# A graph attention layer on eight cores: the first sixteen adjacency tiles loaded one by one, the first p table in other PSUM banks, and another order of the tail

## The chip, the cores and the metric

The kernel runs on 8 cores of one Trainium2 chip, four on each die. Each core works out 1024 of the 8192 output rows and needs nothing from the others. The metric is the device time of the slowest core in microseconds; a profile is of one execution and is shown for its slowest core unless another is named.

## The reference

One graph attention layer over N = 8192 nodes with D = 128 features and a 0/1 adjacency matrix of int32:

```python
Wh = h @ W_w.T
si = Wh @ a1
sj = Wh @ a2
e = si[:, None] + sj[None, :]
e = jnp.where(e >= 0, e, NEG_SLOPE * e)          # NEG_SLOPE = 0.2
e_masked = jnp.where(adj == 0, FILL_VAL, e)
alpha = jax.nn.softmax(e_masked, axis=1)
agg = alpha @ Wh
elu = jnp.where(agg > 0, agg, jnp.expm1(agg))
return _layer_norm(h + elu, gamma, beta)
```

## The kernel before

**Tiles.** The nodes that a row attends to are cut into 64 tiles of 128. For tile t a core loads the adjacency block `adj_sb` (128 x 1024 int32, 0.5 MB), and VectorE makes the weights `wgt` (128 x 1024) from it in one instruction (L600): the larger of a table value p and a column value `g_cols`, masked by the adjacency bits. TensorE then does eight products (L293), one for each block of 128 output rows, into the accumulator `acc`; the right operand is the x tile scaled by `q_cols` (ScalarE, L459), with a column for the denominator. In the trace each product has two records, so a tile has 16.

**The p table** is exp of -0.8 times `rise`, and lies in PSUM. `rise` (the tile `agg`, L583) is the row scores si plus the largest column score so far, cut off at zero. A spread (L288) writes si over all partitions into `p_one`, in two halves; ScalarE copies each half to `si_sb` (L494), VectorE makes `rise` from it, and ScalarE writes the table (L418). The largest column score grows as more x is seen, so there are three stages, tiles 0 to 15, 16 to 39 and 40 to 63, with a table and a set of factors each; the tables alternate between the PSUM tensors `p_one`, `p_two`, `p_one`. Ahead of a stage all x groups up to its end have been scored (L554, 4 tiles to a group), and ScalarE scales the accumulator to the new maximum (L453).

**Loads.** SyncE issues every load on one queue, in the order that `loads_of` writes out: the small `aw_sb`, four x groups of 258 KB, then pairs of adjacency tiles (1 MB each, 128 packets of 8 KB) with the other x groups between them as `X_AT` says. There are 20 tile buffers; the load of tile t from 20 on waits until VectorE has used tile t-20. The last 12 tiles come in two parts: first the left parts of all twelve (640 columns, blocks 0 to 4), then the right parts (384 columns). TensorE does the left parts of tiles 52 to 57, and then waits for the weights of **all twelve** left parts before it works through blocks 0 to 4 of the last six tiles, a block at a time (`end_block`). The right parts follow in the same way.

**The tail.** The eight blocks are finished in parts k = 0 to 3 of 3, 2, 2 and 1 blocks: sums out of PSUM (L466), transpose (L347), copy (L473), product with W (L359), exp and relu (L481, L487), and on VectorE reciprocals (`invert`, L626 and L629), ELU and x (L635, L644), statistics (L652 to L663), `centre` (L669) and `scale` (L679), for which GpSimd makes the power -0.5 (L744). Each part has its store.

The order on each engine is written out by hand; every engine does its instructions in that order.

```python
pe.wait_ge(end_ready, ENDS)
for b in range(3):
    end_block(b)
```

Of the kernel before, what the change touches and what calls it, by code (L numbers as in the profile page):

```python
# [14 lines left out]
P = 128  # L15
# [16 lines left out]
BY_BLOCK = 6  # L32
SPANS = [(0, 5), (5, OWN)]
AHEAD = 4

STAGES = [(0, 16), (16, 40), (40, NT)]

XB = 4
GROUPS = [(t, XB) for t in range(0, NT, XB)]
FIRST_GROUPS = STAGES[0][1] // XB  # L40
X_AT = {1: 4, 3: 5, 5: 6, 7: 7, 9: 8, 10: 9, 14: 10, 18: 11, 22: 12, 26: 13, 30: 14, 34: 15}
MAX_AT = {10: 1, 34: 2}


def loads_of():

    order = [f"x{n}" for n in range(FIRST_GROUPS)] + ["a0"]
    for t in range(2, NT - ENDS, 2):
        for before in (t - 1, t):
            if before in X_AT:  # L50
                order.append(f"x{X_AT[before]}")
        order.append(f"a{t}")
        if t == 4:
            order.append("tail")
    for c in range(len(SPANS)):
        order += [f"{'bc'[c]}{t}" for t in range(NT - ENDS, NT)]
    return order
# [15 lines left out]
def gat_kernel(nc, x_flat, adj_t, a_and_w, w_t_and_rows, out):  # L73

    ctx = ExitStack()
    with ctx:  # L76
# [6 lines left out]
        def sem(name):  # L83
            return ctx.enter_context(nc.semaphore(name))
# [37 lines left out]
        rise = agg[:, :, :].rearrange("p b k -> p (b k)")  # L122
        v1_row, v2_row = (work[:, n, :] for n in range(2))
        v_ps = p_two[:, 0:2 * D]
        wide_ps = p_two[:, 0:2 * D]
        wt_sb = wgb_sb[:, 0:D]
        gamma_sb, beta_sb = (wide_sb[:, n, :] for n in range(2))

        def max_ps_of(s):

            return (p_two, p_two, p_one)[s][:, 512:512 + P]


        turn_ps = [(p_two, p_two, p_one, p_two)[k][:, 0:512] for k in range(len(PARTS))]
        proj_ps = [(p_two, p_two, p_one, p_two)[k][:, 512:1024] for k in range(len(PARTS))]

        w_loaded = sem("w_loaded")
        x_loaded = [sem(f"x_loaded{n}") for n in range(len(GROUPS))]
# [1 line left out]
        rows_wide = sem("rows_wide")  # L140
        rows_ready = sem("rows_ready")
        adj_loaded = [sem(f"adj_loaded{k}") for k in range(BUFS // 2)]
        early_loaded = [sem(f'early_loaded{k}') for k in range(ENDS)]
        late_loaded = [sem(f'late_loaded{k}') for k in range(ENDS)]
        consts_ready = sem("consts_ready")
# [71 lines left out]
        def halves(h):  # L217

            return slice(h * HALF, (h + 1) * HALF)
# [3 lines left out]
        @block.sync  # L223
        def _(sp):
            def load_x(n):
                first, count = GROUPS[n]
                rows = x_flat[first * P * DB:(first + count) * P * DB].rearrange("(p c) -> p c", p=P)
                sp.dma_start(x_sb[:, first:first + count, :].rearrange("p b k -> p (b k)"), rows).then_inc(  # L228
                    x_loaded[n], 16)

            def load_adj(t):
                if t >= BUFS:

                    sp.wait_ge(e_ready, t + 1 - BUFS + 1)
                sp.dma_start(adj_sb[:, t % BUFS:t % BUFS + 2, :].rearrange("p a r -> p (a r)"),  # L235
                             adj_t[t // 2, :, :, :].rearrange("p a r -> p (a r)")).then_inc(
                    adj_loaded[t % BUFS // 2], 16)

            def load_end(t, c):

                if c == 0:

                    sp.wait_ge(e_ready, t - BUFS + 1)
                sp.dma_start(adj_sb[:, t % BUFS, span(c)], adj_t[t // 2, :, t % 2, span(c)]).then_inc(end_sem(t, c), 16)

            def load_tail():
                sp.dma_start(wgb_sb[:, :], w_t_and_rows).then_inc(tail_loaded, 16)  # L247

            def store(k):
                b0, b1 = PARTS[k]  # L250

                sp.wait_ge(out_ready, b1)
                rows = out[b0 * P:b1 * P, :].rearrange("(b p) k -> p b k", p=P)
                sp.dma_start(rows, work[:, b0:b1, :]).then_inc(out_stored, 16)

            sp.dma_start(aw_sb[:, :], a_and_w).then_inc(w_loaded, 16)
            for load in loads_of():
                if load == "tail":
                    load_tail()
                elif load[0] == "x":  # L260
                    load_x(int(load[1:]))
                elif load[0] in "bc":
                    load_end(int(load[1:]), "bc".index(load[0]))
                else:
                    load_adj(int(load[1:]))
            for k in range(len(PARTS)):
                store(k)

            sp.wait_ge(out_stored, 16 * len(PARTS))

        @block.tensor
        def _(pe):
# [54 lines left out]
            def end_block(b, n0=0, n1=BY_BLOCK):  # L327
                for n in range(n0, n1):
                    mm = product(NT - BY_BLOCK + n, b)
                if n1 == BY_BLOCK:  # L330
                    mm.then_inc(block_done, 1)
# [46 lines left out]
            for t in range(NT - ENDS):  # L378
                if t - 1 in MAX_AT:
                    column_max(MAX_AT[t - 1])  # L380
                if t == 8:
                    widen_rows()
                tile(t)

# [18 lines left out]
            pe.wait_ge(end_ready, 2 * ENDS)  # L403
            end_block(5)
            end_block(6)
            end_block(7, 0, 4)
            turn(2)
            end_block(7, 4, BY_BLOCK)
            turn(3)
            project(2)  # L410
            project(3)

        @block.scalar
        def _(act):
            def p_half(s, h):

                act.wait_ge(rise_ready, 2 * s + h + 1)
                nc.scalar.activation((p_one, p_two)[s % 2][:, halves(h)], rise[:, halves(h)], ACT.Exp,  # L418
                                     scale=SLOPE - 1.0).then_inc(p_ready, 1)

            def factors(s):
# [12 lines left out]
            def join(s):  # L434
                t0, t1 = STAGES[s]
                t0 = max(t0, OWN)

                act.wait_ge(q_ready, s + 1)
                nc.scalar.copy(x_sb[:, t0:t1, D:DB],
                               q_cols[:, t0:t1].rearrange("p (b o) -> p b o", o=1)).then_inc(q_joined, 1)  # L440
# [21 lines left out]
            def take_sums(k):  # L462
                b0, b1 = PARTS[k]

                act.wait_ge(block_done, b1)
                nc.scalar.copy(sums[:, b0:b1, :].rearrange("p b k -> p (b k)"),  # L466
                               acc[:, k, 0:(b1 - b0) * DB]).then_inc(sums_taken, 1)
# [21 lines left out]

            act.wait_ge(v_done, 1)  # L490
            nc.scalar.copy(work[:, 0:2, :].rearrange("p n k -> p (n k)"), v_ps).then_inc(v_ready, 1)  # L491
            for h in range(2):
                act.wait_ge(si_wide, h + 1)
                nc.scalar.copy(si_sb[:, halves(h)], p_one[:, halves(h)]).then_inc(si_kept, 1)  # L494

            p_half(0, 0)
            factors(0)
            join_own()
            scale_tile(0)
            p_half(0, 1)  # L500
            join(0)
            for t in range(1, STAGES[0][1]):
                scale_tile(t)
            act.wait_ge(rows_wide, 1)
# [20 lines left out]
            exponential(1)  # L525
            positive(1)
            take_sums(2)
            take_sums(3)
            take_turned(2)
            take_turned(3)  # L530
            for k in (2, 3):
                exponential(k)
# [3 lines left out]
        def _(dve):  # L536
# [39 lines left out]
                                        ALU.subtract).then_inc(gap_ready, 1)  # L576

            def rises(s, h):
                dve.wait_ge(si_kept, h + 1)
                if s > 0:  # L580

                    dve.wait_ge(p_ready, 2 * (s - 1) + h + 1)
                nc.vector.tensor_scalar(rise[:, halves(h)], si_sb[:, halves(h)], top_of(s), 0.0,  # L583
                                        ALU.add, ALU.max).then_inc(rise_ready, 1)

            def leaky(s):
# [10 lines left out]

            def weights(t, part):
                s = stage_of(t)
                return nc.vector.scalar_tensor_tensor(out=wgt[:, t % SLOTS, part], in0=(p_one, p_two)[s % 2][:, part],  # L600
                                                      scalar=g_cols[:, t:t + 1],
                                                      in1=adj_sb[:, t % BUFS, part].bitcast(U32),
                                                      op0=ALU.max, op1=ALU.min)

            def tile(t):
                if t >= SLOTS:

                    dve.wait_ge(used, t - SLOTS + 1)
                s = stage_of(t)
                if t == STAGES[s][0] > 0:  # L610
                    dve.wait_ge(g_ready, s + 1)
                    dve.wait_ge(p_ready, 2 * (s + 1))
                dve.wait_ge(adj_loaded[t % BUFS // 2], 16 * (t // BUFS + 1))
                weights(t, slice(0, ROWS)).then_inc(e_ready, 1)

            def end_tile(t, c):
# [74 lines left out]
            rises(0, 1)  # L691

            dve.wait_ge(g_ready, 1)
            dve.wait_ge(adj_loaded[0], 16)
            for h in range(2):
                dve.wait_ge(p_ready, h + 1)
                weights(0, halves(h)).then_inc(half_ready, 1)
# [26 lines left out]
            invert(0)  # L724
            for k in range(len(PARTS)):
                add_exponential(k)
                if k > 0:
                    scale(k - 1)
                add_positive(k)
                if k + 1 < len(PARTS):  # L730
                    invert(k + 1)
                statistics(k)
                moments(k)
                variance(k)
                centre(k)
            scale(len(PARTS) - 1)

        @block.gpsimd
# [61 lines left out]
```

## Time and profile before

| | before |
|---|---|
| median of 3 runs | 149.32 us (148.55 to 149.49) |
| the profiled execution | 149.24 us, span of its slowest core 147.7 us |
| spans of the eight cores | 146.7 to 147.7 us |
| TensorE | 132.1 us busy, 89% |
| VectorE | 112.7 us busy, 76% |
| ScalarE | 38.9 us busy, 26% |
| DMA | 38.62 MB, 262 GB/s over the span |

The span goes from the first to the last instruction of a core; 1.54 us of the profiled execution lie outside it. Times in the rows below are from the start of the span. A row of a timeline merges instructions of one kind that follow each other: its duration is that of them all.

### The profile page before, as it was taken

The numbers are of one execution on the slowest core, as the hardware profiler recorded it, in microseconds if no ns is written. First come the engines' busy times: TensorE is split into PE (matmuls) and PEld (weight loads), VectorE is DVE, ScalarE is ACT, GpSimd is POOL, SyncE is SP. The second block draws the span as 40 slices with busy tenths as digits, with TensorE's granted clock in tenths as the row PEclk, the third lists the DMA queues.
The fourth block names the chain that finished last, engine by engine and source line by source line (L and its number), as shares of the span: only waits on it lengthen the run. The fifth ranks groups of instructions, "written<-read, shape, count | busy, mean of one in ns | idle before, by whom it ended". The sixth has DMA issues, their size and how long they took to land.

```text
span 147.7 us, 2909 instructions; the slowest of 8 cores (146.7 to 147.7 us)
## 1 busy us (share of the span) xinstructions
PE 132.1 (89%) x1106; PEld 125.5 (85%) x1106; DVE 112.7 (76%) x296; ACT 38.9 (26%) x127; POOL 4.1 (3%) x12
## 2 busy tenths in 40 slices
PE   4978999996998999999999999999999999989600
PEld 2645899996998999999999999999999999979400
DVE  0495998786989978786969899876986499292592
ACT  3116920010017990000000174960000001451510
POOL 3000000000000000000000000000000000020111
PEclk9999999999999999999999999999999999999955
DMA  4899999999999999999999999999999982002011
GB/s 105 210 295 324 316 322 302 320 338 308 349 338 330 328 345 326 334 320 349 321 334 351 320 357 322 340 338 212 344 278 279 268 298 97 0 0 58 0 36 53
DMA packets 10893, 38.62 MB, mean 262 GB/s; under 512 B 1152, under 2 KB 3968, under 8 KB 7552
## 3 DMA queue, kind: packets, MB, share of 16 engines
q1 hardware_dynamic: 10880, 38.44, 81.2%
q8 instruction: 9, 0.15, 0.4%
q14 instruction: 4, 0.03, 0.1%
HBM read 37.91 MB, written 0.52 MB: 260 GB/s over the span
## 4 chain that ended last, share of the span: by engine, by line
PE 61%; DMA 16%; SPq 11%; DVE 4%; issue 3%; ACT 2%; POOL 0%; POOLq 0%; DVEq 0%
PE acc L293 59%; DMA adj_sb<-adj_t 16%; SPq L235 7%; SPq L228 4%; ACT work L481 1%; PE p_two L359 1%; DVE wgt L600 1%; DVE junk L554 1%; DVE work L679 1%; ACT agg L487 1%; POOL rstd L744 0%; PE p_one L359 0%; PE p_two L347 0%; POOLq L76 0%; SPq L247 0%
## 5 line engine op out<-in xcount | busy, mean ns | idle before, releaser
L293 PE MATMUL acc<-x_sb,wgt 128*128 128x129 f32 x896 | 102.7, 276 | 1.8 <-DVE wgt L600 1.7
L293 PEld LDWEIGHTS acc<-x_sb,wgt 128*128 128x128 f32 x896 | 101.1, 192 | 3.0 <-DVE wgt L600 2.6
L600 DVE SCALAR_TENSOR_TENSOR wgt<-p_one,g_cols,adj_sb 128x1024 f32<-128x1024 f32 (+3 forms) x53 | 51.5, 1017 | 11.3 <-DMA adj_sb<-adj_t 10.5
L600 DVE SCALAR_TENSOR_TENSOR wgt<-p_two,g_cols,adj_sb 128x1024 f32<-128x1024 f32 x24 | 30.0, 1278 | 6.1 <-DMA adj_sb<-adj_t 6.0
L459 ACT ACTIVATE x_sb<-x_sb,q_cols 128x128 f32<-128x128 f32 x56 | 16.9, 415 | 0.1
L293 PE MATMUL acc<-own_scaled,wgt 128*128 128x129 f32 x128 | 15.6, 279 | 1.0 <-DVE wgt L600 1.0
L293 PEld LDWEIGHTS acc<-own_scaled,wgt 128*128 128x128 f32 x128 | 14.7, 192 | 2.1 <-DVE wgt L600 1.1
L554 DVE CUSTOM_DVE_ANT_0 junk<-x_sb,work 128x128 f32<-128x128 f32 x64 | 14.5, 285 | 0.0
L425 ACT ACTIVATE g_cols<-gap 128x24 f32<-128x24 f32 (+1 forms) x3 | 0.7, 218 | 36.8 <-DVE gap L575 36.8
L466 ACT COPY sums<-acc 128x258 f32<-128x258 f32 (+2 forms) x4 | 1.5, 375 | 33.0 <-PE acc L293 33.0
L281 PE MATMUL acc<-zeros 128*128 128x387 bf16 x24 | 6.6, 419 | 1.9 <-POOL zeros L752 1.9
L744 POOL TENSOR_TENSOR rstd<-var_eps,minus_half 128x2 f32<-128x2 f32 (+2 forms) x4 | 3.0, 739 | 140.3 <-DVE var_eps L663 140.3
L542 DVE CUSTOM_DVE_ANT_0 junk<-x_sb,work 128x128 f32<-128x128 f32 x8 | 1.8, 286 | 5.7 <-ACT work L491 5.7
L281 PEld LDWEIGHTS acc<-zeros 128*128 128x128 bf16 x24 | 2.8, 119 | 3.7 <-POOL zeros L752 1.9
L554 DVE DVE_READ_ACCUMULATOR2_ANT s_cols<- 128x1 f32 x64 | 5.2, 82 | 0.0
L453 ACT ACTIVATE acc<-acc,shrink 128x129 f32<-128x129 f32 x16 | 4.3, 357 | 2.6 <-PE acc L293 2.6
L635 DVE SCALAR_TENSOR_TENSOR work<-work,x_sb 128x256 f32<-128x256 f32 (+2 forms) x4 | 1.7, 421 | 4.1 <-ACT work L481 4.1
L583 DVE TENSOR_SCALAR agg<-si_sb,top 128x512 f32<-128x512 f32 x6 | 2.9, 481 | 1.0 <-ACT si_sb L494 1.0
L505 ACT COPY wide_sb<-p_two 128x256 f32<-128x256 f32 x1 | 0.4, 372 | 11.5 <-PE p_two L306 11.5
L288 PEld LDWEIGHTS p_one<-ident,si_cols 128*128 128x128 f32 x16 | 2.3, 220 | 1.3 <-DVE si_cols L542 1.3
L418 ACT ACTIVATE p_one<-agg 128x512 f32<-128x512 f32 x4 | 2.4, 599 | 2.2 <-DVE agg L583 2.2
L679 DVE SCALAR_TENSOR_TENSOR work<-work,rstd,wide_sb 128x128 f32<-128x128 f32 x8 | 2.4, 346 | 0.6 <-POOL rstd L744 0.4
(57 smaller groups left out, 46.4 us busy)
## 6 DMA issues: line engine op xcount, KB each, us to landing
adj_sb<-adj_t SPq DMA_DIRECT2D x26, 1024.0 KB, 26.3
x_sb<-x_flat SPq DMA_DIRECT2D x16, 258.0 KB, 19.6
adj_sb<-adj_t SPq DMA_DIRECT2D x12, 320.0 KB, 22.7
adj_sb<-adj_t SPq DMA_DIRECT2D x12, 192.0 KB, 11.9
out<-work SPq DMA_DIRECT2D x2, 128.0 KB, 1.8
out<-work SPq DMA_DIRECT2D x1, 192.0 KB, 3.3
aw_sb<-a_and_w SPq DMA_DIRECT2D x1, 65.0 KB, 1.9
wgb_sb<-w_t_and_rows SPq DMA_DIRECT2D x1, 65.0 KB, 14.4
```

What stands on the lines that cost most here:

```text
L228: sp.dma_start(x_sb[:, first:first + count, :].rearrange("p b k -> p (b k)"), rows).then_inc(x_loaded[n], 16)
L235: sp.dma_start(adj_sb[:, t % BUFS:t % BUFS + 2, :].rearrange("p a r -> p (a r)"), adj_t[t // 2, :, :, :].rearrange("p a r -> p (a r)")).th ...
L281: nc.tensor.matmul(acc[:, n % BANKS, 0:3 * DB], zeros[:, 0:P], zeros[:, :], start=True, stop=True, skip_group_check=True)
L293: return nc.tensor.matmul(acc_of(b), wgt[:, t % SLOTS, b * P:(b + 1) * P], table_of(t), start=False, stop=t == NT - 1, skip_group_check=True)
L418: nc.scalar.activation((p_one, p_two)[s % 2][:, halves(h)], rise[:, halves(h)], ACT.Exp, scale=SLOPE - 1.0).then_inc(p_ready, 1)
L453: nc.scalar.activation(acc_of(b), acc_of(b), ACT.Copy, scale=shrink[:, s, b:b + 1]).then_inc(rescaled, 1)
L459: nc.scalar.activation(table_of(t)[:, 0:D], x_sb[:, t, 0:D], ACT.Copy, scale=q_cols[:, t:t + 1]).then_inc(scaled, 1)
L554: ins = nc.vector.tensor_tensor_reduce(junk[:, n % 2, k, :], x_sb[:, t, 0:D], v2_row, 1.0, 0.0, ALU.mult, ALU.add, s_cols[:, t:t + 1])
L583: nc.vector.tensor_scalar(rise[:, halves(h)], si_sb[:, halves(h)], top_of(s), 0.0, ALU.add, ALU.max).then_inc(rise_ready, 1)
L600: return nc.vector.scalar_tensor_tensor(out=wgt[:, t % SLOTS, part], in0=(p_one, p_two)[s % 2][:, part], scalar=g_cols[:, t:t + 1], in1=ad ...
L679: nc.vector.scalar_tensor_tensor(out=work[:, b, :], in0=work[:, b, :], scalar=rstd[:, b:b + 1], in1=beta_sb[:, :], op0=ALU.mult, op1=ALU.a ...
L744: nc.gpsimd.tensor_tensor(rstd[:, b0:b1], var_eps[:, b0:b1], minus_half[:, b0:b1], ALU.pow).then_inc(rstd_ready, 1)
```

## The change

It has four parts.

- **Single loads.** Tiles 0 to 15 are loaded one at a time, 0.5 MB each in 128 packets of 4 KB, each with a semaphore of its own; from tile 16 on pairs are loaded as before. The load of W, gamma and beta (`wgb_sb`, "tail") goes from behind tile 4 to behind tile 0. Three x groups are read later (10 with tile 18 and not 14, 11 with 21 and not 19, 12 with 24 and not 23), in the load queue and on VectorE.
- **Banks.** The tables go to `p_two`, `p_one`, `p_two`. Since the first table no longer overwrites si in `p_one`, VectorE reads the second half of si for the first stage out of PSUM, and ScalarE copies that half to `si_sb` only after the second half of the table (`keep(1)`). What used `p_two` beside the tables uses `p_one`, and the other way round.
- **Constants.** gamma and beta are spread (`widen_rows`, 2 products) ahead of tile 2 and not of tile 8.
- **Tail.** VectorE does `scale(1)` and `invert(2)` at the end of part 1; before, `invert(2)` stood ahead of the statistics of part 1, and `scale(1)` inside part 2. TensorE transposes part 2 after three of the six last products of block 7, not after four, and ScalarE copies this transpose out ahead of the sums of part 3.

```diff
@@ loads_of
-    order = [f"x{n}" for n in range(FIRST_GROUPS)] + ["a0"]
-    for t in range(2, NT - ENDS, 2):
+    order = [f"x{n}" for n in range(FIRST_GROUPS)] + ["a0", "tail"]
+    for t in range(1, FIRST_PAIR):
+        if t - 1 in X_AT:
+            order.append(f"x{X_AT[t - 1]}")
+        order.append(f"a{t}")
+    for t in range(FIRST_PAIR, NT - ENDS, 2):
@@
-X_AT = {1: 4, 3: 5, 5: 6, 7: 7, 9: 8, 10: 9, 14: 10, 18: 11, 22: 12, 26: 13, 30: 14, 34: 15}
+X_AT = {1: 4, 3: 5, 5: 6, 7: 7, 9: 8, 10: 9, 17: 10, 20: 11, 23: 12, 26: 13, 30: 14, 34: 15}
@@ sync
+            def load_one(t):
+                sp.dma_start(adj_sb[:, t, :], adj_t[t // 2, :, t % 2, :]).then_inc(one_loaded[t], 16)
@@ tensor
-                if t == 8:
+                if t == 2:
                     widen_rows()
@@
-            end_block(7, 0, 4)
+            end_block(7, 0, 3)
             turn(2)
-            end_block(7, 4, BY_BLOCK)
+            end_block(7, 3, BY_BLOCK)
@@ scalar
-            for h in range(2):
-                act.wait_ge(si_wide, h + 1)
-                nc.scalar.copy(si_sb[:, halves(h)], p_one[:, halves(h)]).then_inc(si_kept, 1)
-
+            keep(0)
             p_half(0, 0)
             factors(0)
             join_own()
             scale_tile(0)
             p_half(0, 1)
             join(0)
+            keep(1)
@@
             take_sums(2)
+            take_turned(2)
             take_sums(3)
-            take_turned(2)
@@ vector, rises
-                dve.wait_ge(si_kept, h + 1)
+                if s == 0 and h == 1:
+
+                    dve.wait_ge(si_wide, 2)
+                    si = p_one[:, halves(1)]
+                else:
+                    dve.wait_ge(si_kept, h + 1)
+                    si = si_sb[:, halves(h)]
@@ vector, tail
                 add_exponential(k)
-                if k > 0:
+                if k in (1, 3):
                     scale(k - 1)
                 add_positive(k)
-                if k + 1 < len(PARTS):
+                if k in (0, 2):
                     invert(k + 1)
                 statistics(k)
@@
                 centre(k)
+                if k == 1:
+                    scale(1)
+                    invert(2)
```

The load queue of SyncE from its first load on, before (a DMA of 128x2048 is a pair of tiles, one of 128x516 an x group):

```order
L256 DMA aw_sb<-a_and_w 128x130
L228 DMA x_sb<-x_flat 128x516 x4
L235 DMA adj_sb<-adj_t 128x2048
L228 DMA x_sb<-x_flat 128x516
L235 DMA adj_sb<-adj_t 128x2048
L228 DMA x_sb<-x_flat 128x516
L235 DMA adj_sb<-adj_t 128x2048
L247 DMA wgb_sb<-w_t_and_rows 128x130
```

The same place after:

```order
L263 DMA aw_sb<-a_and_w 128x130
L232 DMA x_sb<-x_flat 128x516 x4
L236 DMA adj_sb<-adj_t 128x1024
L254 DMA wgb_sb<-w_t_and_rows 128x130
L236 DMA adj_sb<-adj_t 128x1024
L232 DMA x_sb<-x_flat 128x516
L236 DMA adj_sb<-adj_t 128x1024 x2
L232 DMA x_sb<-x_flat 128x516
L236 DMA adj_sb<-adj_t 128x1024 x2
```

Sixteen single loads stand where eight pairs stood, and the constants have moved ahead of tile 1.

VectorE in the tail, from the end of the first part to the positive part of part 2, before (256 columns are a part of two blocks, 384 the first part of three):

```order
L635 SCALAR_TENSOR_TENSOR work<-work,x_sb 128x256
L679 SCALAR_TENSOR_TENSOR work<-work,rstd,wide_sb 128x128 x3
L644 SCALAR_TENSOR_TENSOR agg<-agg,work 128x256
L626 TENSOR_SCALAR den<-sums 128x2
L629 RECIPROCAL rden<-den 128x2
L652 BN_STATS stats<-agg 128x6 x2
L658 BN_AGGR mean_var<-stats 128x2 x2
L663 TENSOR_SCALAR var_eps<-mean_var 128x2
L669 SCALAR_TENSOR_TENSOR work<-agg,mean_var,wide_sb 128x128 x2
L635 SCALAR_TENSOR_TENSOR work<-work,x_sb 128x256
L679 SCALAR_TENSOR_TENSOR work<-work,rstd,wide_sb 128x128 x2
L644 SCALAR_TENSOR_TENSOR agg<-agg,work 128x256
```

The same place after:

```order
L656 SCALAR_TENSOR_TENSOR work<-work,x_sb 128x256
L700 SCALAR_TENSOR_TENSOR work<-work,rstd,wide_sb 128x128 x3
L665 SCALAR_TENSOR_TENSOR agg<-agg,work 128x256
L673 BN_STATS stats<-agg 128x6 x2
L679 BN_AGGR mean_var<-stats 128x2 x2
L684 TENSOR_SCALAR var_eps<-mean_var 128x2
L690 SCALAR_TENSOR_TENSOR work<-agg,mean_var,wide_sb 128x128 x2
L700 SCALAR_TENSOR_TENSOR work<-work,rstd,wide_sb 128x128 x2
L647 TENSOR_SCALAR den<-sums 128x2
L650 RECIPROCAL rden<-den 128x2
L656 SCALAR_TENSOR_TENSOR work<-work,x_sb 128x256
L665 SCALAR_TENSOR_TENSOR agg<-agg,work 128x256
```

The two scales of part 1 stood between the two sums of part 2 and now stand ahead of both.

## Rows read from the trace of the kernel before

**Rows 1.** The chain that ended last, in order of time: start, duration, what.

```profile
18.52 23.21 DMA adj_sb<-adj_t
...
44.82 1.29 DVE wgt L600
...
46.16 36.22 PE acc L293 x320
...
82.60 42.36 PE acc L293 x376
```

**Rows 2.** Timeline of VectorE, core 1: the last left parts (x14: two left, twelve right).

```profile
110.44 1.68 DVE L600 SCALAR_TENSOR_TENSOR wgt<-p_one,g_cols,adj_sb 128x640 f32<-128x640 f32 x2 [0.16 <-DMA adj_sb<-adj_t]
...
118.04 8.00 DVE L600 SCALAR_TENSOR_TENSOR wgt<-p_one,g_cols,adj_sb 128x640 f32<-128x640 f32 x14 [1.78 <-DMA adj_sb<-adj_t]
```

**Rows 3.** Core 4, timelines of TensorE and of VectorE around the same place.

```profile
45.04 36.22 PE L293 MATMUL acc<-x_sb,wgt 128*128 128x129 f32 x320 [0.35 <-DVE wgt L600]
...
119.50 5.18 PE L293 MATMUL acc<-x_sb,wgt 128*128 128x129 f32 x44 [0.72 <-DVE wgt L600]
...
117.75 8.06 DVE L600 SCALAR_TENSOR_TENSOR wgt<-p_one,g_cols,adj_sb 128x640 f32<-128x640 f32 x14 [2.14 <-DMA adj_sb<-adj_t]
```

**Rows 4.** Busy time by stretch, core 0 and then core 1; the last three columns are clock, DMA share, GB/s.

```profile
16.00:48.00 32.00, 29.70 (x255) 28.63 (x254) 28.44 (x83) 7.91 (x28) 0.00 (x0) 1.00 0.99 329
48.00:74.00 26.00, 26.00 (x234) 26.00 (x235) 20.82 (x48) 6.84 (x24) 0.00 (x0) 1.00 1.00 334
78.00:98.00 20.00, 20.00 (x180) 19.85 (x179) 18.80 (x30) 10.90 (x38) 0.00 (x0) 1.00 1.01 336
...
16.00:48.00 32.00, 29.88 (x253) 28.56 (x252) 28.08 (x83) 7.55 (x27) 0.00 (x0) 1.00 0.98 327
48.00:74.00 26.00, 26.00 (x233) 25.86 (x233) 21.36 (x48) 7.18 (x26) 0.00 (x0) 1.00 0.99 332
78.00:98.00 20.00, 20.00 (x180) 19.86 (x179) 18.43 (x30) 10.55 (x37) 0.00 (x0) 1.00 0.99 337
100.00:109.00 9.00, 9.00 (x83) 9.00 (x82) 7.46 (x8) 0.00 (x0) 0.00 (x0) 1.00 0.96 280
```

**Rows 5.** Timeline of VectorE, core 1: tile 14, second rise of stage 1, tile 18.

```profile
41.82 1.28 DVE L600 SCALAR_TENSOR_TENSOR wgt<-p_one,g_cols,adj_sb 128x1024 f32<-128x1024 f32 x1 [0.39 <-DMA adj_sb<-adj_t]
...
43.87 0.48 DVE L583 TENSOR_SCALAR agg<-si_sb,top 128x512 f32<-128x512 f32 x1
...
48.65 1.28 DVE L600 SCALAR_TENSOR_TENSOR wgt<-p_two,g_cols,adj_sb 128x1024 f32<-128x1024 f32 x1 [0.16 <-DMA adj_sb<-adj_t]
```

**Rows 6.** Timelines of core 1 around the first tile: VectorE, ScalarE, TensorE.

```profile
12.92 0.48 DVE L583 TENSOR_SCALAR agg<-si_sb,top 128x512 f32<-128x512 f32 x1 [1.00 <-ACT si_sb L494]
13.56 0.75 DVE L600 SCALAR_TENSOR_TENSOR wgt<-p_one,g_cols,adj_sb 128x512 f32<-128x512 f32 x1
14.82 0.75 DVE L600 SCALAR_TENSOR_TENSOR wgt<-p_one,g_cols,adj_sb 128x512 f32<-128x512 f32 x1 [0.51 <-ACT p_one L418]
...
12.30 0.59 ACT L494 COPY si_sb<-p_one 128x512 f32<-128x512 f32 x1 [3.49 <-PE p_one L288]
14.20 0.58 ACT L418 ACTIVATE p_one<-agg 128x512 f32<-128x512 f32 x1
...
12.93 0.82 PE L275 MATMUL acc<-zeros 128*128 128x387 bf16 x4
14.45 2.33 PE L293 MATMUL acc<-own_scaled,wgt 128*128 128x129 f32 x16 [0.71 <-DVE wgt L600]
```

**Rows 7.** Tail of core 1: VectorE, then ScalarE.

```profile
139.70 0.43 DVE L635 SCALAR_TENSOR_TENSOR work<-work,x_sb 128x256 f32<-128x256 f32 x1 [1.47 <-ACT work L481]
140.05 0.61 DVE L679 SCALAR_TENSOR_TENSOR work<-work,rstd,wide_sb 128x128 f32<-128x128 f32 x2
140.57 0.42 DVE L644 SCALAR_TENSOR_TENSOR agg<-agg,work 128x256 f32<-128x256 f32 x1
...
139.56 0.63 ACT L487 ACTIVATE agg<-p_one,rden 128x128 f32<-128x128 f32 x2
```

**Rows 8.** Loads of the left parts: size and time to landing.

```profile
adj_sb<-adj_t SPq DMA_DIRECT2D x12, 320.0 KB, 22.7
```

More of the change, by code:

```diff
@@ L34 @@
 AHEAD = 4
+FIRST_PAIR = 16
 STAGES = [(0, 16), (16, 40), (40, NT)]
@@ L52, in loads_of @@
         order.append(f"a{t}")
-        if t == 4:
-            order.append("tail")
     for c in range(len(SPANS)):
@@ L124, in gat_kernel @@
         v_ps = p_two[:, 0:2 * D]
-        wide_ps = p_two[:, 0:2 * D]
+        wide_ps = p_one[:, 0:2 * D]
         wt_sb = wgb_sb[:, 0:D]
@@ L129, in max_ps_of @@
         def max_ps_of(s):
-            return (p_two, p_two, p_one)[s][:, 512:512 + P]
-        turn_ps = [(p_two, p_two, p_one, p_two)[k][:, 0:512] for k in range(len(PARTS))]
-        proj_ps = [(p_two, p_two, p_one, p_two)[k][:, 512:1024] for k in range(len(PARTS))]
+            return (p_two, p_one, p_two)[s][:, 512:512 + P]
+        turn_ps = [(p_one, p_one, p_two, p_one)[k][:, 0:512] for k in range(len(PARTS))]
+        proj_ps = [(p_one, p_one, p_two, p_one)[k][:, 512:1024] for k in range(len(PARTS))]
         w_loaded = sem("w_loaded")
@@ L142, in gat_kernel @@
         adj_loaded = [sem(f"adj_loaded{k}") for k in range(BUFS // 2)]
+        one_loaded = [sem(f'one_loaded{k}') for k in range(FIRST_PAIR)]
         early_loaded = [sem(f'early_loaded{k}') for k in range(ENDS)]
@@ L263, in _ @@
                     load_end(int(load[1:]), "bc".index(load[0]))
+                elif int(load[1:]) < FIRST_PAIR:
+                    load_one(int(load[1:]))
                 else:
@@ L414, in _, with keep @@
         def _(act):
+            def keep(h):
+                act.wait_ge(si_wide, h + 1)
+                nc.scalar.copy(si_sb[:, halves(h)], p_one[:, halves(h)]).then_inc(si_kept, 1)
             def p_half(s, h):
                 act.wait_ge(rise_ready, 2 * s + h + 1)
-                nc.scalar.activation((p_one, p_two)[s % 2][:, halves(h)], rise[:, halves(h)], ACT.Exp,
+                nc.scalar.activation((p_two, p_one)[s % 2][:, halves(h)], rise[:, halves(h)], ACT.Exp,
                                      scale=SLOPE - 1.0).then_inc(p_ready, 1)
@@ L578, in rises @@
             def rises(s, h):
-                dve.wait_ge(si_kept, h + 1)
+                if s == 0 and h == 1:
[4 more added lines that the diff above has]
+                    si = si_sb[:, halves(h)]
                 if s > 0:
                     dve.wait_ge(p_ready, 2 * (s - 1) + h + 1)
-                nc.vector.tensor_scalar(rise[:, halves(h)], si_sb[:, halves(h)], top_of(s), 0.0,
+                nc.vector.tensor_scalar(rise[:, halves(h)], si, top_of(s), 0.0,
                                         ALU.add, ALU.max).then_inc(rise_ready, 1)
@@ L599, in weights @@
                 s = stage_of(t)
-                return nc.vector.scalar_tensor_tensor(out=wgt[:, t % SLOTS, part], in0=(p_one, p_two)[s % 2][:, part],
+                return nc.vector.scalar_tensor_tensor(out=wgt[:, t % SLOTS, part], in0=(p_two, p_one)[s % 2][:, part],
                                                       scalar=g_cols[:, t:t + 1],
@@ L612, in tile @@
                     dve.wait_ge(p_ready, 2 * (s + 1))
-                dve.wait_ge(adj_loaded[t % BUFS // 2], 16 * (t // BUFS + 1))
+                if t < FIRST_PAIR:
+                    dve.wait_ge(one_loaded[t], 16)
+                else:
+                    dve.wait_ge(adj_loaded[t % BUFS // 2], 16 * ((t - FIRST_PAIR) // BUFS + 1))
                 weights(t, slice(0, ROWS)).then_inc(e_ready, 1)
@@ L693, in _ @@
             dve.wait_ge(g_ready, 1)
-            dve.wait_ge(adj_loaded[0], 16)
+            dve.wait_ge(one_loaded[0], 16)
             for h in range(2):
```

## The prediction

> **What bounds the kernel now.** I read the chain of waits first. It runs through DMA into tile 14, then VectorE, and from 46.16 us, where tile 15 starts on TensorE, through TensorE alone: 320 records in 36.22 us, then 376 in 42.36 us, 0.113 us each, so 1.81 us a tile [rows 1]. That invites a simple reading: whatever makes tile 15 start earlier moves the end by as much. The question is what is nearly as late as TensorE behind tile 15, and the chain does not show that.
>
> So I looked at the one place where TensorE waits for many loads at once: ahead of the end blocks it needs the weights of all twelve left parts. The second row of products holds 332 records ahead of that wait (17 tiles of 16 and six of 10), so core 1 reaches it at 82.60 + 332 x 0.1127 = 120.0 us. VectorE starts the last two left parts at 118.04, after a wait of 1.78 us for DMA, and two of them take 1.68 us: ready at 119.72 [rows 2]. TensorE could thus begin at 119.79 at the earliest (0.07 us from weights to products, as on core 4, next), and it does at 120.0. The slack of the slowest core is **0.2 us**.
>
> Core 4 shows what happens without it. It started tile 15 at 45.04, 1.12 us ahead of core 1, was early at the same wait, and sat 0.72 us until 119.50, directly after its two last left parts (117.75 + 1.68 = 119.43) [rows 3]. Of a lead of 1.12 us it kept 0.5. There are thus two limits of nearly one length: TensorE's work, and the stream of loads up to the last left part.
>
> The stream has no air in it: the DMA share is 0.98 to 1.01 in three stretches from 16 to 98 us, at 327 to 337 GB/s [rows 4], and a left part lands 22.7 us after its issue [rows 8], so the queue is deep. Its end moves only with its bytes, which stay, and with how fast they go.
>
> **The head.** VectorE's second rise waited 1.00 us for ScalarE's copy of si, which began at 12.30 and took 0.59 [rows 6]. Read from PSUM it can start at about 12.30. It took 0.48 us from SBUF; the nearest instruction that reads 512 columns of PSUM took 0.75, so it ends between 12.8 and 13.05. The Trainium skill (VectorE: DVE Perf Modes, Why PSUM operands drop a tier) holds fp32 with a PSUM operand to the plain rate, which speaks for the upper value. It costs nothing either way: ScalarE comes to the second table half only after the scaling of tile 0, now without the second copy ahead of it. From its start at 14.20 minus the 0.59 us copy and the 0.4 us by which the rise had held up the first half, I get 13.2, and the second half of tile 0's weights starts at about 13.8 in place of 14.82: 1.0 us. The first half is ready at about 13.7 (was 13.56 + 0.75 = 14.31). TensorE is then held by its own clearing of the accumulator, which ends at 12.93 + 0.82 = 13.75; it started at 14.45, so it gains 0.7 us. The late copy keep(1) and the constants (two products, done by TensorE anyway) stand where ScalarE is far ahead of TensorE and the small load has landed before tile 1; nothing waits for them. The eight more issues on SyncE cost nothing, since the queue is 22.7 us deep.
>
> **Tile 15.** VectorE got tile 14 at 41.82, when its pair landed [rows 5]. A pair is 1.049 MB / 337 GB/s = 3.1 us of the stream; loaded alone, tile 14 comes 1.6 us earlier and tile 15 at the old time. X group 10 (0.264 MB, 0.8 us) now stands behind them; the cost of the single loads, 1.0 us (next part), takes this back. So tile 14's weights start at about 40.4, tile 15 lands at about 42.0; between the two VectorE no longer scores group 10 but still does the second rise and small steps, 43.87 to 44.82 = 0.95 us [rows 5]. Tile 15 starts at about 42.7 on VectorE, is ready at 44.0, and TensorE starts it at 44.0 and not 46.16: **2.2 us earlier**.
>
> **Where that goes.** Tile 18 lands with the same bytes before it as now, so 1.0 us later, and is ready at 48.65 + 1.28 + 1.0 = 50.9. TensorE took it at 46.16 + 3 x 1.81 = 51.6. The lead is cut to 0.7 us there. The rest goes at the twelve left parts, which land 1.0 us later too.
>
> **The cost of the singles.** No single 4 KB load is in the trace, so I bound its price by what smaller packets did. Between 78 and 98 us there are only 8 KB packets; from 16 to 48 us seven x groups (5 to 11, by their places between the pairs) of 2 KB packets are mixed in, from 48 to 74 us four. On core 1 that made 327 and 332 GB/s of 337: 10,464 KB x (1/327 - 1/337) + 8,632 KB x (1/332 - 1/337) (1 GB/s is 1 KB per us) is 0.95 + 0.39 = 1.34 us for some 1,050 packets more than 8 KB ones would have been, 1.3 ns each; on core 0 (329, 334, 336) 0.67 + 0.16 = 0.83 us, 0.8 ns each [rows 4]. The change adds 16 x 64 = 1,024 packets: **0.8 to 1.3 us**. The dearest row is the stretch of left parts, 2.5 KB packets out of longer rows: 280 GB/s, 2,520 KB x (1/280 - 1/337) = 1.5 us for 680 more packets, 2.2 ns each, which makes 2.3 us. The other end is zero, if a 4 KB packet is as good as one of 8 KB. I take 1.0 us: the x groups are in the same stretch and under the same load as the singles.
>
> **The tail.** At 139.70 VectorE added exp of part 2, did the two scales of part 1 (0.61 us) and came to the next sum at 140.57; what that needs from ScalarE was there at 139.56 + 0.63 = 140.19 [rows 7]. Without the scales it starts at 140.22, and the 0.35 us carry through to the last store, since everything behind is one sequence. The scales now run at about 135.5 us, in a gap of VectorE. The copy of the transpose moved ahead of the last sums gives at most 0.05 us. Together **0.4 us**. Cover: were GpSimd's power late, the reciprocals of part 2 would wait behind it, but nobody needs them before 139 us.
>
> **The sum.** End blocks start at 119.79 + 1.0 = 120.8 and not 120.0: +0.8. Tail: -0.4. On the profiled execution's own 149.24 us, which is 0.08 under the median, this gives **149.6 us**.
>
> **Rivals.** (a) *The singles cost nothing.* The stream ends on time, end blocks start at 119.79: 149.24 - 0.2 - 0.4 = 148.6. For it: core 0's 334 of 336 GB/s with four x groups. (b) *They cost what the left parts cost.* Both are pieces of longer rows in HBM. End blocks start at 122.1: 149.24 + 2.1 - 0.4 = 150.9, slower; from a cost of 2.2 us on the loss passes 1%. Against it: the x rows. The Trainium skill (DMA: Bandwidth & Descriptors, the rule under Measured) asks for batches of at least 1 MiB; the singles go from 1 MB to half. How far it holds in a queue this deep no row of before tells; were it to hold, the price would be that of (b). (c) *The stream is not what times the left parts*: if they came later only because buffers came free late, an earlier VectorE would pull them forward, and TensorE would keep the lead that tile 18 allows at no cost, 51.6 - 49.9 = 1.7 us: 149.24 - 1.7 - 0.4 = 147.1. Against it: the share of 0.98 to 1.01 and 22.7 us from issue to landing. That the change does not do what it says is little to fear: the order of the instructions is as told.
>
> **How the numbers follow.** Forecast 149.6 (148.9 to 150.3 by its cost bounds): 0.52. (a) 0.22, (b) 0.16, (c) 0.10. The range is 148.4 to 150.9; it leaves out (c) and the upper half of (b). About 1%, 1.5 us, is what a measurement of this kernel can tell from no change. Faster than 147.8 is (c): 0.10; slower than 150.8 is half of (b) and a little of the forecast through the slowest of eight cores: 0.12; within 1%: 0.78.
>
> **What would show it.** In the profile of the changed kernel: the first product at 13.7 to 13.8 us; tile 15 at 44 us; a wait of TensorE for weights at tile 18 or 20, and another of 1 us or more ahead of the end blocks, which start at 120.5 to 121; 44 records later everything as before; GB/s from 4 to 40 us some 3% lower; VectorE's two sums of part 2 without anything between them. I am wrong if the end blocks start before 119.5 us (then the stream got faster or was not the limit), or after 121.5 (then 4 KB packets are dear).

## The result

The changed kernel takes 154.56 us (median of four runs, 153.75 to 155.03) against 149.41 us before: ratio 1.0347, 95% interval 1.0282 to 1.0412. It is **slower by 5.2 us**. The forecast was 149.6 us, range 148.4 to 150.9; the time lies outside it. The profiled execution took 153.75 us, with spans of 150.9 to 151.9 us.

### The profile page after: what moved, and what is told of

It is laid out like the page before. It is cut to its first block, busy times and chain, and to the rows that moved or that the text cites. A ratio compares the mean times of both kernels' runs of the same rounds, so it can differ in the third digit from the quotient of the medians.

```text
span 151.9 us, 2917 instructions; the slowest of 8 cores (150.9 to 151.9 us)
## 1 busy us (share of the span) xinstructions
PE 132.7 (87%) x1106; PEld 125.6 (83%) x1106; DVE 113.9 (75%) x296; ACT 39.1 (26%) x127; POOL 4.1 (3%) x12
## 4 chain that ended last, share of the span: by engine, by line
PE 53%; DMA 30%; SPq 7%; DVE 3%; ACT 2%; issue 2%; POOL 0%; POOLq 0%; DVEq 0%
PE acc L302 52%; DMA adj_sb<-adj_t 30%; SPq L236 4%; SPq L232 3%; DVE wgt L618 1%; ACT work L495 1%; PE p_one L368 1%; ACT agg L501 1%; POOL rstd L768 0%; PE p_one L356 0%; POOLq L79 0%; PE p_two L368 0%; SPq L254 0%; DVE agg L665 0%; DVE stats L673 0%
## 5 line engine op out<-in xcount | busy, mean ns | idle before, releaser
L618 DVE SCALAR_TENSOR_TENSOR wgt<-p_two,g_cols,adj_sb 128x1024 f32<-128x1024 f32 (+3 forms) x53 | 51.9, 1018 | 11.4 <-DMA adj_sb<-adj_t 10.8
L618 DVE SCALAR_TENSOR_TENSOR wgt<-p_one,g_cols,adj_sb 128x1024 f32<-128x1024 f32 x24 | 30.0, 1280 | 8.2 <-DMA adj_sb<-adj_t 7.0
L432 ACT ACTIVATE p_two<-agg 128x512 f32<-128x512 f32 x4 | 2.4, 598 | 5.3 <-DVE agg L601 5.3
L297 PE MATMUL p_one<-ident,si_cols 128*128 128x128 f32 x16 | 2.6, 307 | 0.2
L368 PE MATMUL p_one<-wgb_sb,num_t 128*128 128x128 f32 x12 | 2.0, 292 | 0.7 <-ACT num_t L487 0.7
```

The costliest lines, as they stand in the source:

```text
L297: mm = nc.tensor.matmul(p_one[:, b * P:(b + 1) * P], si_cols[:, b:b + 1].broadcast_to([P, P]), ident[:, :], start=True, stop=True)
L368: mm = nc.tensor.matmul(blocks_of(k, proj_ps[k])[:, b - b0, :], num_t[:, b, :], wt_sb[:, :], start=True, stop=True)
```

## The profile after

The chain of waits of the slowest core (core 2), in order of time (start, duration, what), answers to [rows 1]:

```profile
30.02 24.68 DMA adj_sb<-adj_t
54.80 1.29 DVE wgt L618
56.13 31.36 PE acc L302 x272
...
87.71 42.21 PE acc L302 x376
```

The last DMA on the chain is no longer that of tile 14 or 15 but that of the pair 18 and 19 (272 records are 17 tiles, 18 to 34). It released VectorE at 54.80 us, where before tile 18 started at 48.65 [rows 5]: **6.15 us later**. From there TensorE is the chain again, and the second long row starts at 87.71, 5.1 us later than before [rows 1].

TensorE's timeline on the same core up to there; in brackets the wait ahead of a row and who ended it:

```profile
13.88 2.02 PE L302 MATMUL acc<-own_scaled,wgt 128*128 128x129 f32 x16
...
25.20 2.05 PE L302 MATMUL acc<-own_scaled,wgt 128*128 128x129 f32 x16 [0.71 <-DVE wgt L618]
27.55 3.84 PE L302 MATMUL acc<-own_scaled,wgt 128*128 128x129 f32 x32 [0.30 <-DVE wgt L618]
33.26 5.63 PE L302 MATMUL acc<-x_sb,wgt 128*128 128x129 f32 x48 [1.87 <-DVE wgt L618]
...
41.31 2.05 PE L302 MATMUL acc<-x_sb,wgt 128*128 128x129 f32 x16 [2.20 <-DVE wgt L618]
44.18 11.24 PE L302 MATMUL acc<-x_sb,wgt 128*128 128x129 f32 x96 [0.82 <-DVE wgt L618]
56.13 31.36 PE L302 MATMUL acc<-x_sb,wgt 128*128 128x129 f32 x272 [0.71 <-DVE wgt L618]
```

The head gained what it should: the first product is at 13.88 us, 14.45 before [rows 6]. Then TensorE runs dry again and again while the single tiles come in. VectorE's timeline says whom it waited for there and at the last left parts:

```profile
39.97 1.28 DVE L618 SCALAR_TENSOR_TENSOR wgt<-p_two,g_cols,adj_sb 128x1024 f32<-128x1024 f32 x1 [2.31 <-DMA adj_sb<-adj_t]
...
48.24 1.28 DVE L618 SCALAR_TENSOR_TENSOR wgt<-p_two,g_cols,adj_sb 128x1024 f32<-128x1024 f32 x1
...
54.80 2.48 DVE L618 SCALAR_TENSOR_TENSOR wgt<-p_one,g_cols,adj_sb 128x1024 f32<-128x1024 f32 x2 [1.71 <-DMA adj_sb<-adj_t]
...
121.22 8.05 DVE L618 SCALAR_TENSOR_TENSOR wgt<-p_two,g_cols,adj_sb 128x640 f32<-128x640 f32 x14 [1.05 <-DMA adj_sb<-adj_t]
```

Tile 15 starts on VectorE at 48.24 us. The last two left parts are ready at 121.22 + 1.68 = 122.9 us, 3.2 us later than before [rows 2]; TensorE reaches them at 87.71 + 332 x 0.1123 = 125.0 and does not wait, and neither does any other core. The loss was made earlier.

Busy time by stretch, core 2 (last columns: clock, DMA share, GB/s), for [rows 4]:

```profile
16.00:48.00 32.00, 25.73 (x216) 24.59 (x217) 23.42 (x71) 4.21 (x15) 0.00 (x0) 1.00 0.99 306
48.00:74.00 26.00, 25.29 (x218) 24.46 (x217) 20.71 (x48) 9.92 (x35) 0.00 (x0) 1.00 1.00 326
78.00:98.00 20.00, 20.00 (x179) 19.86 (x179) 18.59 (x35) 5.44 (x20) 0.00 (x0) 1.00 1.00 345
```

The DMA engines are as busy as before (share 0.99) and move 306 GB/s in place of 327 (306 to 319 over the eight cores, before 326 to 329). That alone is 32 us x 21 GB/s = 0.67 MB, 2 us of the stream, not 6. The rest is in a place that no average shows. A load runs on 16 DMA engines and counts as landed when the last of them is done. I took from the traces, for every load, the time between the first and the last of its 16 completions, and averaged over the eight cores:

| | first to last completion, loads landing at 50 to 60 us | last load of the kernel lands at |
|---|---|---|
| before | 3.0 us | 124.2 us |
| changed | 8.0 us | 127.1 us |

The 16 engines drift apart while the single loads run, and stay apart to the end of the loads. So the tile that VectorE waits for is late by the lateness of the slowest engine, while the fast engines fetch tiles that nobody needs yet.

How much of the delay is rate and how much is drift can be read from the load of tiles 18 and 19. Over the eight cores, the average of its 16 completions is at 48.9 us, 1.9 us later than before (47.0), and the last of them at 53.5 us, 5.1 us later (48.4). So 1.9 us is the lower rate, and 3.2 us is the spread. One x group less (0.264 MB, 0.8 us) stands ahead of this load than before: group 11 has moved from ahead of tile 18 to ahead of tile 20. The single loads thus cost this tile some 6 us.

## Experiments

Each ratio is to the kernel before, run beside it on the same chip. Three chips were used, and they differ: the kernel before takes 151.09 us on that of experiments 1 to 4, 149.33 us on that of 5 to 8 and 149.64 us on that of 9. So ratios and not times are compared, and times read from profiles of different chips only roughly.

**1. The change without its single loads.** Pairs for tiles 0 to 15, all else as changed.

```diff
-    for t in range(1, FIRST_PAIR):
-        ...
-    for t in range(FIRST_PAIR, NT - ENDS, 2):
+    for t in range(2, NT - ENDS, 2):
```

> The changed kernel with tiles 0 to 15 loaded in pairs of 1 MB again, in the same order; banks, constants, x groups and tail stay changed. If the single loads are the whole loss (my theory), it comes out at or under the kernel before, 148.6 to 149.2 us, since the new tail gives 0.4 us; the last left parts' weights are ready at 119.7 again. Rival: the banks, the constants or the later x groups cost something, then it stays above 150.5 us. The gain of the head should vanish at the twelve left parts either way.

Ratio 0.9965 (0.9932 to 0.9998). The whole loss is gone, and a small gain is left. Banks, constants, x groups and tail together cost nothing.

**2. The single loads alone,** in the kernel before.

```diff
+                sp.dma_start(adj_sb[:, t, :], adj_t[t // 2, :, t % 2, :]).then_inc(one_loaded[t], 16)
```

> The kernel before with one edit, tiles 0 to 15 loaded one at a time from the same HBM layout (4 KB out of every 8 KB row). If the single loads are the loss: 154 to 156 us, tile 18 lands 5 to 6 us later than before and the 16 landings of one load drift apart to 6 us or more. Rival, that banks and x order matter: under 152 us.

Ratio 1.0455 (1.040 to 1.051), 6.9 us: 158.07 us, more than the 154 to 156 that I had expected. Tile 18's load lands at 57.2 us (average of the eight cores, 48.4 before on another chip), and the drift is 8.4 us. It is worse than the whole change, by more than its tail accounts for; I come back to the x groups at 9. The stretch from 16 to 48 us of its slowest core:

```profile
16.00:48.00 32.00, 25.71 (x209) 23.81 (x208) 22.63 (x68) 4.07 (x16) 0.00 (x0) 1.00 0.99 294
```

**3. Single loads from a contiguous place.** The same packets, sizes and semaphores; only where the bytes lie in HBM differs.

```diff
-                sp.dma_start(adj_sb[:, t, :], adj_t[t // 2, :, t % 2, :]).then_inc(one_loaded[t], 16)
+                sp.dma_start(adj_sb[:, t, :], adj_one[t, :, :]).then_inc(one_loaded[t], 16)
```

> The changed kernel, but tiles 0 to 15 stand in HBM one behind the other, each 0.5 MB without gaps, so that a single load reads 4 KB packets that are contiguous; packets, sizes, semaphores and order are those of the changed kernel. Theory 'stride' (a read of every other 4 KB is what is slow): the stream goes at 325 GB/s or more from 16 to 48 us, and the time is 148.5 to 149.8 us. Rival 'packets' (4 KB packets or half-size loads are dear wherever they lie): 153.5 to 155 us as the changed kernel.

Ratio 1.0006 (0.998 to 1.0033). Moving the bytes takes away 3.4%, some 5 us. What is left against experiment 1, 0.4% or 0.6 us (the two intervals overlap a little), is what 1,024 more packets and eight more loads cost, less anything that the earlier tiles give. Slowest core, 16 to 48 us:

```profile
16.00:48.00 32.00, 30.89 (x260) 29.41 (x259) 27.73 (x75) 9.00 (x32) 0.00 (x0) 1.00 1.00 325
```

**4. Pairs in 4 KB packets.** The kernel before; the two tiles of a pair go to buffers that are not neighbours, so that a load of 1 MB has 256 packets.

```diff
+                if t < 16:
+                    first = slot_of(t)
+                    sp.dma_start(adj_sb[:, first:first + 3:2, :], adj_t[t // 2, :, :, :]).then_inc(
+                        adj_loaded[t % BUFS // 2], 16)
```

> The kernel before, but the pairs of tiles 0 to 15 go to buffers that are not neighbours, so that each 1 MB load has 256 packets of 4 KB and reads both halves of every 8 KB row. Theory 'packets': 153 us or more, as with single loads. Theory 'stride': within 1 us of the kernel before, since the bytes read at one time are the same; the packets alone then cost 0 to 1.3 us of the stream.

Ratio 1.0045 (1.0019 to 1.0071), 0.7 us for the same 1,024 packets. The edit has a second part that the cut does not show: as the two tiles of a pair do not free neighbouring buffers, the load of a pair from tile 20 on waits for one more tile to be used. So 0.7 us is the price of both. Its profile shows the wait that I had forecast for the whole change. TensorE, slowest core:

```profile
47.20 36.22 PE L303 MATMUL acc<-x_sb,wgt 128*128 128x129 f32 x320 [0.70 <-DVE wgt L610]
...
122.10 5.18 PE L303 MATMUL acc<-x_sb,wgt 128*128 128x129 f32 x44 [1.15 <-DVE wgt L610]
```

It does not wait from tile 15 to the end blocks, and there it waits 1.15 us for the twelfth left part. Four of the eight cores wait there, 0.97 to 1.48 us; before, core 4 alone did (0.72 us), and in experiment 1, on this same chip, one core did (0.51 us).

**5. Rows 12 KB apart.** The single tiles two to a row, with 4 KB of padding behind them.

```diff
+    adj_one = given("adj_one", [FIRST_PAIR // 2, P, 3, ROWS], I32)
```

> The changed kernel, its single tiles laid out with 12 KB from row to row in place of 8 KB (two tiles and 4 KB of padding), 4 KB packets as before. Theory 'which places' (rows 8 KB apart keep a load on one half of something that the address decides): rows 12 KB apart alternate between the halves, so it is as fast as the contiguous singles, 150.5 to 151.5 us on this chip (ratio 1.00 to 1.01). Rival 'gaps' (what is skipped between two reads costs): 12 KB leaves larger gaps than 8 KB, so 156 us or more (ratio 1.035 or more).

Ratio 0.9978 (0.9947 to 1.0009): as fast as contiguous tiles, though now 8 KB and not 4 KB are skipped behind every piece. The gaps are not the cause.

**6. Rows 16 KB apart,** four tiles to a row.

```diff
+    adj_one = given("adj_one", [FIRST_PAIR // 4, P, 4, ROWS], I32)
```

> The changed kernel, its single tiles laid out four to a row, 16 KB from row to row. Theory 'which places': a load is kept to a quarter, the stream falls well under the 306 GB/s of the changed kernel between 16 and 48 us, and the time is 160 us or more (ratio over 1.06). Rival 'gaps': a little slower than at 8 KB, ratio 1.04 to 1.06. Rival that 8 KB alone is a bad case: as the contiguous singles.

Ratio 1.0362 (1.0314 to 1.041): the same as at 8 KB (1.0347), not worse. The stretch from 16 to 48 us of the slowest core of experiment 5 and of experiment 6:

```profile
16.00:48.00 32.00, 31.25 (x274) 30.67 (x274) 28.21 (x84) 10.74 (x38) 0.00 (x0) 1.00 0.99 332
```

```profile
16.00:48.00 32.00, 27.38 (x216) 26.23 (x217) 23.30 (x70) 4.09 (x15) 0.00 (x0) 0.95 1.00 311
```

So the expectation of a quarter (over 1.06) fell, and with it the idea that every doubling of the distance shuts out another half. In these four layouts, a load of 4 KB pieces is slow when its pieces lie 2 or 4 blocks of 4 KB apart, and not when they lie 1 or 3 apart; whether even and odd is the rule beyond them no run shows. The drift of the engines, worked out as above, follows the same line; the last column is the mean duration of a 4 KB packet on core 1:

| pieces of 4 KB, apart by | ratio | before, same chip | first to last completion at 50 to 60 us | last load lands | 4 KB packet |
|---|---|---|---|---|---|
| 4 KB (contiguous) | 1.0006 | 151.09 us | 4.0 us | 126.4 us | 199 ns |
| 8 KB (the change) | 1.0347 | 149.41 us | 8.0 us | 127.1 us | 222 ns |
| 8 KB (experiment 2) | 1.0455 | 151.09 us | 8.4 us | 131.0 us | 235 ns |
| 12 KB | 0.9978 | 149.33 us | 3.4 us | 124.3 us | 193 ns |
| 16 KB | 1.0362 | 149.33 us | 7.5 us | 127.1 us | 221 ns |
| pair, both halves | 1.0045 | 151.09 us | 2.8 us | 127.5 us | 203 ns |

The load of tiles 18 and 19 tells the two parts of the delay apart again, on one chip: with rows 12 KB apart the average of its 16 completions is at 46.0 us and the last at 47.7, with rows 16 KB apart at 49.1 and 53.4. Of the 5.7 us between the last ones, 3.1 us are the average and 2.6 us the spread.

The time does not simply follow the end of the loads: in the change they end 2.9 us later than before (127.1 against 124.2), and the kernel takes 5.2 us more. What the other 2 us come from is argued and not shown by a run of its own: the drift makes each tile of the starved first third wait for one late engine. In every run here drift and a lower rate come together.

**7. Contiguous ends.** Experiment 1, and the left and right parts of the last twelve tiles (2.5 KB and 1.5 KB pieces out of rows of 8 KB) contiguous in HBM.

```diff
-                sp.dma_start(adj_sb[:, t % BUFS, span(c)], adj_t[t // 2, :, t % 2, span(c)]).then_inc(end_sem(t, c), 16)
+                sp.dma_start(adj_sb[:, t % BUFS, span(c)], (adj_left, adj_right)[c][t - (NT - ENDS), :, :]).then_inc(end_sem(t, c), 16)
```

> Pairs for tiles 0 to 15, the other three parts of the change, and the left and right parts of the last twelve tiles contiguous in HBM. If the left parts' 280 GB/s come from their gaps too (they read 2.5 KB of every 8 KB), they go at 320 GB/s or more, and the weights of the twelfth left part, which hold TensorE, are ready 1 to 2 us earlier: ratio 0.985 to 0.992 to before. If 2.5 KB packets are dear by themselves: ratio 0.996, as without.

Ratio **0.9926** (0.9898 to 0.9954), the fastest version here: 1.1 us, just short of the 0.985 to 0.992 that I had expected. On its slowest core the last left part is ready at 114.81 + 0.88 = 115.7 us, 4 us earlier than before, and no core waits at the end blocks any more: from there on TensorE's own work is the limit, and the rest of the lead is worth nothing.

```profile
114.81 0.88 DVE L614 SCALAR_TENSOR_TENSOR wgt<-p_two,g_cols,adj_sb 128x640 f32<-128x640 f32 x1 [0.42 <-DMA adj_sb<-adj_left]
```

**8. The same with contiguous single tiles.**

> The whole change with contiguous single tiles and contiguous left and right parts. If the singles cost 0.6 us of the stream by their packets and TensorE is held by the last left part: 0.3 to 0.8 us slower than pairs_ends. If the earlier tiles 0 to 15 count once the left parts come earlier: equal to it or faster, ratio under 0.985.

Ratio 1.0009 (0.9984 to 1.0035), 0.8% or 1.1 us behind experiment 7 on the same chip; a little more than I had expected. Single loads do not pay even where they lie well.

**9. Four parts apart, on one chip.** The new tail alone; contiguous ends alone; experiment 7 with x groups 10 to 12 at their old places; experiment 7 with single contiguous loads for tiles 0 to 3 only. The cuts show the edits of the last two against the changed kernel.

```diff
@@ the x groups
-X_AT = {1: 4, 3: 5, 5: 6, 7: 7, 9: 8, 10: 9, 17: 10, 20: 11, 23: 12, 26: 13, 30: 14, 34: 15}
+X_AT = {1: 4, 3: 5, 5: 6, 7: 7, 9: 8, 10: 9, 14: 10, 18: 11, 22: 12, 26: 13, 30: 14, 34: 15}
@@ the single tiles
-FIRST_PAIR = 16
+FIRST_PAIR = 4
```

> The kernel before with the new tail order alone. My sum has 0.4 us for it: ratio 0.995 to 0.999, and in the profile 9.4 to 9.6 us from the last product of block 7 to the end of the span, where before has 10.0. Rival: the gain lies elsewhere (head), then the distance stays 10.0 us and the ratio 1.00.

> The kernel before with the left and right parts of the last twelve tiles contiguous in HBM, nothing else. By my reading the slack ahead of the end blocks is 0.2 us and TensorE is as late itself, so earlier left parts give at most a few tenths: ratio 0.995 to 1.000; the last left part's weights are ready at 118.5 us or earlier (119.7 before) and no core waits for them. Rival, that the loads are the limit in many runs and not only in some cores: ratio under 0.994.

> As pairs_ends, with the x groups 10 to 12 back at their old places (14, 18, 22). If the later x groups matter (they let tiles 14 to 23 land 0.8 us earlier while TensorE is starved): 0.3 to 0.8 us slower than pairs_ends, ratio 0.996 or more. If TensorE is already ahead there: the same ratio, 0.992 to 0.994.

> As pairs_ends, but tiles 0 to 3 loaded one by one from a contiguous place, so that tiles 0 and 2 come early at the price of 256 more packets and not 1,024. If each single load costs the stream 0.05 us: equal to pairs_ends within 0.3 us. If single loads cost by being many small ones in the starved stretch: ratio between 0.993 and 0.997. A kernel faster than all others if the early tiles count.

The tail alone: 0.9971 (0.995 to 0.9992), 0.43 us. Ends alone: 0.998 (0.9957 to 1.0004), not clear of nothing, as expected. Old x places: 0.9981 (0.9956 to 1.0006). Four singles: 0.9997 (0.9967 to 1.0028), above both ratios that I had thought possible. The last two are above experiment 7's 0.9926, but that ran on another chip, so I read them as a hint only: the later x groups probably give some of the gain, as the distance between experiment 2 and the change (1.0455 and 1.0347, also on two chips) says too, and even four single loads give nothing.

From 100 to 109 us, slowest core (core 7), with the ends contiguous and nothing else changed:

```profile
100.00:109.00 9.00, 9.00 (x83) 9.00 (x82) 8.40 (x9) 0.00 (x0) 0.00 (x0) 1.00 1.00 328
```

Before it was 280 GB/s on core 1 [rows 4] with the same packets of 2.5 KB. These two cores are the extremes: over the eight cores the rate was 280 to 302, in the mean 291 GB/s, and is now 308 to 328, in the mean 318 (core 1: 321). So the dearest row of the prediction, 57 GB/s under the 337 of large packets, was in its larger part one of place and not of packet size.

The tail's chain, before, with the tail alone and in the changed kernel, from the copy of the last sums to the last scale:

```profile
137.70 0.28 ACT sums L466
...
145.15 0.35 DVE work L679
```

```profile
138.41 0.28 ACT sums L466
...
140.75 0.43 DVE agg L644
...
145.33 0.35 DVE work L679
```

```profile
142.67 0.28 ACT sums L480
...
145.01 0.43 DVE agg L665
...
149.60 0.35 DVE work L700
```

From the copy to the last scale it is 7.45 us before, then 6.92 us and 6.93 us. From the sum of part 2 to the last scale all three take the same, 4.58 or 4.59 us (before: 140.57 [rows 7] to 145.15). The new order is worth 0.5 us in the trace.

## Why the prediction was wrong

- **What bounds the kernel** (two limits of one length, 0.2 us apart, the second being the stream of loads): this held for the kernel before. Experiment 4 made the kernel 0.7 us longer, and TensorE waited exactly at the end blocks, 1.15 us. Of the earlier head nothing reached the end: banks, constants, x groups and tail together give 0.35% (experiment 1), the tail alone 0.29% (experiment 9).
- **The head**: forecast 13.75 us for the first product, measured 13.88. The second rise took 0.75 us from PSUM on core 2, the upper of my two values, and nobody waited for it.

```profile
12.32 0.75 DVE L601 TENSOR_SCALAR agg<-p_one,top 128x512 f32<-128x512 f32 x1 [0.38 <-PE p_one L297]
```

- **The tail**: forecast 0.4 us, measured 0.43 us by itself.
- **The cost of the singles: this step failed.** I priced the load by its packets, 0.8 to 1.3 us for 1,024 more of them, took 1.0, and had 2.3 us for the worst. As a price of loads that lie together that was close: 0.6 us in experiment 3 against 1, 1.1 us in experiment 8 against 7, and 0.7 us in experiment 4. But the place in HBM was not in the sum at all, and it is some 5 us (1.0347 against 1.0006 with the bytes together). The row that held it was in front of me: 280 GB/s for the left parts. I read it as a price of small packets, divided it by packets, and got 2.2 ns each; experiment 9 shows the same packets on the same core at 321 GB/s once they lie together.
- **Tile 15 and "where that goes"** fell with it. Tile 15 was to start on VectorE at 42.7 us and started at 48.24. I let a tile land later by its share of the mean rate. Tile 18 came 6.15 us later, where the mean rate from 16 to 48 us gives 2 us. There was a slip besides: "the same bytes before it as now" is wrong by x group 11, 0.8 us, so by my own price tile 18 would have landed 0.2 us later and not 1.0, and rival (c), whose lead was what tile 18 allows, 0.8 us lower. The forecast does not rest on it, as it was added up at the left parts. The wait was to be at tile 18 (found, 0.71 us, but after 0.8 to 2.2 us at several tiles before) and above all ahead of the end blocks (none there): the delay was no longer a matter of when the stream ends but of when the last engine is done with each tile. The sign that I had named for being wrong, end blocks after 121.5 us, came (125.0), but not what it was to mean: 4 KB packets are not dear, 4 KB pieces 8 KB apart are. The rate from 4 to 40 us was to be 3% lower; on the slowest core it was 10% lower (279 against 309 GB/s).
- **Rival (b)** had the right mechanism in half a sentence ("both are pieces of longer rows") and the wrong size, 150.9 us; I gave it 0.16. The Trainium skill's rule of batches of at least 1 MiB (DMA: Bandwidth & Descriptors, Measured), which I had named beside it, is not what struck here: half-size loads from a contiguous place cost 0.4% (experiment 3) to 0.8% (experiment 8).
- The traces show a strong dependence on the distance between the pieces: 8 and 16 KB are slow, 4 and 12 KB are not. The same page of the Trainium skill (DMA: Bandwidth & Descriptors, Latency and other measured facts) reports for copies in HBM that row pitches at large powers of two lose rate (207 GB/s at 512 KiB, 103 at 4 MiB) and that padding by 4 KiB restores it, and calls channel aliasing an inference. The remedy agrees with experiment 5, where 4 KB of padding to the row took the whole loss away; its large pitches no run here shows.

What stays open: that an address bit picks between two parts of the memory is my reading of four distances, not shown, and the expectation that it led me to at 16 KB was wrong. Nor do I know whether it matters that all eight cores read the same halves at the same time; the program is one for all cores, and I did not try it. Why the engines drift apart rather than slow down together is not shown either.

## What to carry to other kernels

Splitting a load changes where its bytes lie as well as how many packets it has; lay out in HBM what one load reads as one piece, or pad the rows (from 8 to 12 KB here), before judging the split. Where a load counts as landed only with its last engine, look at the completions of single loads and not only at GB/s: here the average completion of tile 18's load moved by 1.9 us and the last one by 5.1 us. And before pricing a gain at the head, look for the other limit that is as long: a core that runs ahead and gives it back, as core 4 did, shows it.

## What the hardware showed that I had not expected

- 4 KB pieces read 8 or 16 KB apart by all 16 DMA engines: 294 to 311 GB/s in the slowest core from 16 to 48 us, 221 to 235 ns a packet on core 1; 4 or 12 KB apart 325 to 332 GB/s, 193 to 199 ns.
- The completions of one load drift from 3 to 8 us apart in that case, and stay so for 50 us after the last such load.
- 2.5 KB pieces out of 8 KB rows: 291 GB/s from 100 to 109 us (mean of eight cores, 280 to 302); the same pieces contiguous: 318 GB/s (308 to 328).
- fp32 `tensor_scalar` on 512 columns: 0.48 us from SBUF [rows 6], 0.75 us from PSUM.
